# A deformable-convolution block on one core: VectorE's sums, differences and low parts each carry a wait of their own map, and ScalarE rounds them map by map

## The chip, the core and the metric

One core of a Trainium2 chip. The time is the device time of the whole kernel in microseconds (us). Engines are named as in the profile: PE (TensorE, matrix products), DVE (VectorE), ACT (ScalarE), POOL (GpSimd), SP (SyncE, which only issues transfers here).

## What is computed

The input `x` is (4, 128, 80, 80) in float32. The reference, cut to its core:

```python
out_normal = _conv(x, w_normal)
offset = concatenate([_conv(x, w_offx), _conv(x, w_offy)], axis=1)
out_x = _deform_conv(x, offset, w_dx)     # 9 taps, each pixel sampled bilinearly at its own offset
out_y = _deform_conv(x, offset, w_dy)     # the same samples, other weights
out = _conv(concatenate([out_normal, out_x, out_y], axis=1), w_fusion)
out = relu(_bn(out, ...bn1))
out = _bn(_conv(out, w_conv2), ...bn2)
return relu(out + x)
```

All convolutions are 3x3 over 128 channels (the fusion over 3 x 128).

## The kernel before

**Strips and steps.** Each image is cut into 10 strips of 8 rows (640 pixels); 40 strips in all, in a software pipeline of 44 steps. Step i works on several strips at once: it gathers and samples strip i (9 taps of 5 tiles of 128 pixels), makes the fusion's inputs of strip i-1, the fusion (job "F") of strip i-2, the second convolution (job "C") of strip i-4, and the normal convolution ("N") of strip i. What each engine does in a tap is written out by hand in program order; engines wait for each other by semaphores alone (`at_least` is a wait on the next instruction).

**Gather and sampling.** POOL issues one indirect DMA for each tile of each tap (L350): 45 a strip, 1800 in all, into 15 slots `cells`. A gather waits until VectorE has used its slot (`mixed_done`) and for a pacing semaphore that PE counts up. For each tap VectorE then makes five `mixed` (L756), ScalarE five `samp` (`left`, L535), VectorE five more operations on `samp` (L762), PE turns them into PSUM (`turned`, L431), ScalarE rounds them (`samp_hi`), and VectorE takes what is left (`samp_lo`, L708), whose first input lies in PSUM. In the first image the upper cells are scaled by ScalarE (`upper`).

**High and low parts.** Each float32 operand of a product goes through PE as a rounded part and the rest, in three products. So the inputs of the fusion exist three times: in float32 (`d_raw`, which the profile calls d_lo_f, since both share memory), rounded (`d_hi`, by ScalarE) and the rest (`d_lo`, by VectorE).

**The fusion's inputs.** The three maps (normal, x and y) of a strip lie in `raw`, written by ScalarE from PSUM at the end of the strip's own step (`n_out` counts the normal map's halves, `acc_out` those of the other two). In the next step VectorE forms, per map, the sums and differences of neighbouring rows (`sums`, after the second fusion group) and differences of rows two apart (`zs`, after the fourth), all by `combine` at L832. ScalarE rounds each set with one instruction for all three maps (`sums_high`, `zs_high`), and VectorE subtracts in `sums_low` and `zs_low` one or more taps later. After `zs`, VectorE forms the low part of the fusion's output (`mid`, L950), which needs ScalarE's `mid` of L667; ScalarE, after `zs_high`, saves two rows (`keep`), copies a border row of `mid`, and goes on to the next tap's `left`.

Of the kernel before, what the change touches and what calls it, by code (L numbers as in the profile page):

```python
# [17 lines left out]
ROWS = 8  # L18
# [120 lines left out]
def at_least(eng, sem, value):  # L139

    if isinstance(value, int) and value <= 0:
        return
    eng.wait_ge(sem, value)


def deform_block(nc, x, xflat, xpair, weights, bn, const, out):
    ctx = ExitStack()
    with ctx:
# [382 lines left out]
        def _(eng):  # L531
# [77 lines left out]

            def sums_high(s):  # L610

                at_least(eng, sums_done, 6 * s + 6)
                copy(d_hi[:, :, SUM_ROW:D_ROWS, 1:1 + W], d_raw[:, :, SUM_ROW:D_ROWS, 1:1 + W]).then_inc(sums_hi, 1)

            def zs_high(s):

                at_least(eng, zs_done, 7 * s + 7)
                copy(d_hi[:, :, 0:Z_ROWS - 1, 1:1 + W], d_raw[:, :, 0:Z_ROWS - 1, 1:1 + W]).then_inc(zs_hi, 1)
                at_least(eng, last_done, s)
                copy(keep[:], raw[:, :, ROWS - 2:ROWS, :]).then_inc(keep_done, 1)  # L620

            def step(i, par, fl):
                for k in range(TAPS):
# [21 lines left out]
                    for job, q in fl.done[k]:  # L645
# [10 lines left out]
                        if job == "F" and q == T - 1:  # L656
                            s = i - 2
                            if fl.mtop:
                                at_least(eng, mid_lo_done, s)
                                at_least(eng, c_done, 2 * (s - 2) + 2)  # L660
                                copy(mid[:, par, :, 0, 1:1 + W], mid[:, 1 - par, :, ROWS, 1:1 + W].bitcast(F32),
                                     scale=strip_const(s, 2)).then_inc(mtop_done, 1)
                            if fl.fuse:
                                at_least(eng, f_three, s + 1)
                                at_least(eng, f_four, s + 1)
                                at_least(eng, c_done, 2 * (s - 2) + 2)
                                eng.activation(mid[:, par, 0, 1:1 + ROWS, 1:1 + W], mid_f[:], ACT.Relu)\  # L667
                                    .then_inc(mid_hi_done, 1)
                            if fl.rows:
                                zs_high(i - 1)  # L670
                            if fl.mbot:
                                at_least(eng, mid_lo_done, s + 1 if fl.fuse else s)
                                at_least(eng, c_done, 2 * (s - 3) + 2)
                                copy(mid[:, 1 - par, :, SLOT_ROWS - 1, 1:1 + W], mid[:, par, :, 1, 1:1 + W].bitcast(F32),
                                     scale=strip_const(s - 1, 3)).then_inc(mbot_done, 1)
# [29 lines left out]
        def _(eng):  # L705
            def low(dst, src, hi):

                return eng.tensor_tensor(dst, src, hi.bitcast(F32), ALU.subtract)  # L708
# [121 lines left out]
            def combine(dst, a, b, op):  # L830

                return eng.scalar_tensor_tensor(out=dst, in0=a, scalar=1.0, in1=b, op0=ALU.mult, op1=op)  # L832

            def sums(s):

                at_least(eng, n_out, 2 * s + 2)
                at_least(eng, acc_out, 4 * s + 4)
                for g in range(3):
                    even, odd = (raw[:, g].rearrange("p (i z) w -> p i z w", z=2)[:, :, z, :] for z in range(2))
                    to = d_raw[:, g, :, 1:1 + W]  # L840
                    combine(to[:, SUM_ROW:SUM_ROW + PAIRS, :], even, odd, ALU.add).then_inc(sums_done, 1)
                    combine(to[:, DIFF_ROW:D_ROWS, :], odd, even, ALU.subtract).then_inc(sums_done, 1)

            def zs(s):

                for g in range(3):
                    to = d_raw[:, g, :, 1:1 + W]
                    combine(to[:, 1:HR, :], raw[:, g, 0:HR - 1, :], raw[:, g, 2:HR + 1, :], ALU.subtract).then_inc(zs_done, 1)
                    combine(to[:, HR:Z_ROWS - 1, :], raw[:, g, HR - 1:ROWS - 2, :], raw[:, g, HR + 1:ROWS, :],
                            ALU.subtract).then_inc(zs_done, 1)  # L850
                to = d_raw[:, :, :, 1:1 + W]
                if s % STRIPS:
                    at_least(eng, keep_done, s)
                    ins = combine(to[:, :, 0, :], keep[:, :, 1, :], raw[:, :, 1, :], ALU.subtract)
                else:
                    ins = eng.tensor_scalar(to[:, :, 0, :], raw[:, :, 1, :], -1.0, None, ALU.mult)
                ins.then_inc(zs_done, 1)

            def sums_low(s):

                at_least(eng, sums_hi, s + 1)
                for g in range(3):
                    for first in (SUM_ROW, DIFF_ROW):
                        rows = slice(first, first + PAIRS)
                        ins = low(d_lo[:, g, rows, 1:1 + W], d_raw[:, g, rows, 1:1 + W], d_hi[:, g, rows, 1:1 + W])
                ins.then_inc(sums_low_done, 1)

            def zs_low(s):

                at_least(eng, zs_hi, s + 1)  # L870
                for g in range(3):
                    for rows in (slice(0, HR), slice(HR, Z_ROWS - 1)):
                        ins = low(d_lo[:, g, rows, 1:1 + W], d_raw[:, g, rows, 1:1 + W], d_hi[:, g, rows, 1:1 + W])
                ins.then_inc(zs_low_done, 1)

# [20 lines left out]
            def step(i, par, fl):  # L896
                for k in range(TAPS):
# [21 lines left out]
                    for job, q in fl.done[k]:  # L919
# [18 lines left out]
                        if job == "F" and q == T - 1:  # L938
                            if fl.fuse:
                                at_least(eng, f_done, T * s + 4)  # L940
                                eng.scalar_tensor_tensor(out=mid_odd, in0=bank_rows, scalar=minus1[:], in1=mid_odd,
                                                         op0=ALU.mult, op1=ALU.add).then_inc(f_four, 1)
                            if fl.rows:
                                zs(i - 1)
                            if fl.fuse:
                                at_least(eng, mid_hi_done, s + 1)
                                for half in range(2):
                                    rows = slice(half * HR, half * HR + HR)
                                    to = slice(1 + half * HR, 1 + half * HR + HR)
                                    ins = eng.scalar_tensor_tensor(  # L950
                                        out=mid[:, par, 1, to, 1:1 + W], in0=mid_f[:, rows, :], scalar=0.0,
                                        in1=mid[:, par, 0, to, 1:1 + W].bitcast(F32),
                                        op0=ALU.max, op1=ALU.subtract)
                                ins.then_inc(mid_lo_done, 1)
# [72 lines left out]
```

## Time and profile before

| | us |
|---|---|
| median of 3 runs | 2672.19 |
| lowest, highest | 2653.64, 2672.3 |
| the profiled execution's own time | 2661.92 |
| its span, first to last instruction | 2660.1 |
| PE, DVE, ACT, POOL busy in the span | 2361.2, 2252.6, 1565.6, 2000.7 |

The profiled execution is one of its own, 10 us under the median. Busy is time with an instruction in the engine. A gather is counted as busy on POOL from its start to the end of its issuing; the data land later.

### The profile page before, as it was taken

What the parts mean: (1) busy time and instruction counts of PE and PEld (TensorE: products, weight loads), DVE (VectorE), ACT (ScalarE), POOL (GpSimd) and SP (SyncE); (2) the same over time, 40 slices, a digit from 0 to 9 for tenths busy, and PEclk for the clock granted to TensorE, in tenths of its full rate; (3) what the DMA queues carried; (4) which work ended last, traced back from release to release, by engine and by line L of the source; (5) the groups of instructions that cost most, each with busy time, mean ns of one, the idle gap of its engine ahead of it and who ended that gap; (6) DMA issues with size and microseconds to landing.
All of it is one profiled execution on the core that took longest, in us unless ns stands there. A gap on an engine that the chain in (4) does not pass through costs nothing.

```text
span 2660.1 us, 46973 instructions
## 1 busy us (share of the span) xinstructions
PE 2361.2 (89%) x15680; PEld 2323.2 (87%) x15680; DVE 2252.6 (85%) x5999; ACT 1565.6 (59%) x3577; POOL 2000.7 (75%) x1807
## 2 busy tenths in 40 slices
PE   3667899998999989989999999999989999899897
PEld 3567888998999989989899998998989988888897
DVE  5788888888998988988888898998888888888862
ACT  5777877877655555655555555555555555555531
POOL 7777777777777777777777777777777777777740
PEclk9879999999999999999999999999999999999999
DMA  7766777777777777777777777766666666666640
GB/s 223 214 213 211 241 229 222 227 226 222 220 226 241 220 227 232 228 233 233 233 231 240 239 238 225 234 206 206 200 205 195 207 197 204 198 196 206 194 126 25
DMA packets 179139, 564.89 MB, mean 212 GB/s; under 512 B 32721, under 2 KB 34129, under 8 KB 178769
## 3 DMA queue, kind: packets, MB, share of 16 engines
q0 software_dynamic: 144000, 471.97, 58.8%
q1 hardware_dynamic: 34896, 89.91, 9.6%
q8 instruction: 125, 2.05, 0.3%
q14 instruction: 118, 0.96, 0.1%
HBM read 527.41 MB, written 34.34 MB: 211 GB/s over the span
## 4 chain that ended last, share of the span: by engine, by line
DVE 38%; PE 26%; ACT 12%; DMA 11%; issue 9%; POOL 4%; ACTq 0%; DVEq 0%; POOLq 0%; SPq 0%
DVE mixed L756 9%; DMA cells<-slope_table,index 9%; DVE d_lo_f L832 6%; PE work L388 6%; PE work L391 5%; DVE d_lo L708 5%; PE work L394 5%; DVE samp L762 5%; DVE samp_lo L708 5%; ACT samp L535 4%; POOL cells L350 4%; ACT samp_hi L534 3%; DMA cells<-in_xpair,index 3%; PE turned L431 2%; PE acc L388 2%
## 5 line engine op out<-in xcount | busy, mean ns | idle before, releaser
L350 POOL DMA_INDIRECT cells<-slope_table,index x1350 | 1489.7, 1103 | 411.7 <-issue 208.8
L535 ACT ACTIVATE samp<-mixed,wgt 128x128 f32<-128x128 f32 x1800 | 649.1, 397 | 602.8 <-DVE mixed L756 600.0
L756 DVE SCALAR_TENSOR_TENSOR mixed<-cells,wgt 128x256 f32<-128x256 f32 x1350 | 575.6, 476 | 158.4 <-DMA cells<-slope_table,index 155.8
L350 POOL DMA_INDIRECT cells<-in_xpair,index x450 | 501.3, 1114 | 148.9 <-issue 86.3
L388 PE MATMUL work<-d_hi,w_hi 128*128 128x320 f32 x1440 | 480.9, 334 | 75.4 <-ACT off_s L534 73.6
L762 DVE SCALAR_TENSOR_TENSOR samp<-mixed,wgt,samp 128x128 f32<-128x128 f32 x1800 | 515.3, 345 | 29.8 <-ACT samp L535 29.3
L391 PE MATMUL work<-d_lo,w_hi 128*128 128x320 f32 x1440 | 464.4, 322 | 0.0
L394 PE MATMUL work<-d_hi,w_lo 128*128 128x320 f32 x1440 | 463.7, 322 | 0.0
L388 PE MATMUL acc<-samp_hi,w_hi 128*128 128x320 f32 x1440 | 451.3, 313 | 0.0
L391 PE MATMUL acc<-samp_lo,w_hi 128*128 128x320 f32 x1440 | 448.3, 311 | 0.0
L394 PE MATMUL acc<-samp_hi,w_lo 128*128 128x320 f32 x1440 | 447.3, 311 | 0.0
L431 PE MATMUL turned<-cst,samp 128*128 128x128 f32 x1800 | 264.5, 279 | 192.3 <-DVE samp_lo L708 173.9
L431 PEld LDWEIGHTS turned<-cst,samp 128*128 128x128 f32 x1800 | 213.6, 142 | 219.1 <-DVE samp L762 110.0
L388 PEld LDWEIGHTS work<-d_hi,w_hi 128*128 128x128 f32 x1440 | 282.3, 196 | 84.5 <-ACT off_s L534 82.2
L708 DVE TENSOR_TENSOR samp_lo<-turned,samp_hi 128x640 fp32r<-128x640 f32 x360 | 294.2, 817 | 47.7 <-ACT samp_hi L534 47.6
L391 PEld LDWEIGHTS work<-d_lo,w_hi 128*128 128x128 f32 x1440 | 283.7, 197 | 0.0
L394 PEld LDWEIGHTS work<-d_hi,w_lo 128*128 128x128 f32 x1440 | 283.2, 197 | 0.0
L534 ACT ACTIVATE d_hi<-d_lo_f 128x1920 fp32r<-128x1920 f32 (+2 forms) x120 | 153.2, 1277 | 213.0 <-DVE d_lo_f L832 207.2
L388 PEld LDWEIGHTS acc<-samp_hi,w_hi 128*128 128x128 f32 x1440 | 276.8, 192 | 0.0
L391 PEld LDWEIGHTS acc<-samp_lo,w_hi 128*128 128x128 f32 x1440 | 276.0, 192 | 0.0
L394 PEld LDWEIGHTS acc<-samp_hi,w_lo 128*128 128x128 f32 x1440 | 274.6, 191 | 0.0
L534 ACT ACTIVATE samp_hi<-turned 128x640 fp32r<-128x640 f32 x360 | 248.3, 690 | 20.5 <-PE turned L431 18.9
(86 smaller groups left out, 4198.5 us busy)
## 6 DMA issues: line engine op xcount, KB each, us to landing
cells<-slope_table,index POOLq DMA_INDIRECT x1350, 3.9
slope<-in_xpair SPq DMA_DIRECT2D x54, 384.0 KB, 5.3
slope_table<-slope SPq DMA_DIRECT2D x54, 384.0 KB, 4.1
x_raw<-in_xflat SPq DMA_DIRECT2D x40, 410.0 KB, 4.6
resid<-in_x SPq DMA_DIRECT2D x40, 320.0 KB, 5.2
out<-resid SPq DMA_DIRECT2D x40, 320.0 KB, 4.1
cells<-in_xpair,index POOLq DMA_INDIRECT x450, 3.9
w_lo_f<-in_weights SPq DMA_DIRECT2D x4, 576.0 KB, 8.6
```

The costliest lines, as they stand in the source:

```text
L350: eng.indirect_dma_start(out=cells[:, g, :], out_offset=None, in_=cell_rows, in_offset=bass.IndirectOffsetOnAxis(ap=index[:, par, j, k:k + ...
L388: ins = eng.matmul(dst, w_hi[:, w], hi, start=start, stop=False, skip_group_check=True)
L391: ins = eng.matmul(dst, w_hi[:, w], lo, start=False, stop=False, skip_group_check=True)
L394: return eng.matmul(dst, w_lo[:, w], hi, start=False, stop=stop, skip_group_check=True)
L431: ins = eng.transpose(turned[:, j * 128:(j + 1) * 128], samp[:, tp, j, :], ident)
L534: return eng.activation(dst, src, ACT.Copy)
L535: return eng.activation(dst, src, ACT.Copy, scale=scale)
L708: return eng.tensor_tensor(dst, src, hi.bitcast(F32), ALU.subtract)
L756: eng.scalar_tensor_tensor(out=both, in0=corner[:, g, :, 1, :], scalar=wgt[:, par, 1, 0, j, k:k + 1], in1=base, op0=ALU.mult, op1=ALU.add, ...
L762: eng.scalar_tensor_tensor(out=samp[:, tp, j], in0=mixed[:, tp, j, C:2 * C], scalar=wgt[:, par, 1, 1, j, k:k + 1], in1=samp[:, tp, j], op0 ...
L832: return eng.scalar_tensor_tensor(out=dst, in0=a, scalar=1.0, in1=b, op0=ALU.mult, op1=op)
```

## The change

Four edits. `sums` and `zs` put a wait on every one of their pieces, for the evacuation of the map that it reads, instead of one wait ahead of `sums`; `zs` does its operation on row 0 of all three maps first instead of last. ScalarE rounds sums and differences in three instructions, one for each map, each of which waits for its own map's pieces. `sums_low` and `zs_low` put a wait on each piece, for its own map's rounding. ScalarE's `mid` is made in two halves, and each half of VectorE's low part waits for its own.

```diff
             def sums_high(s):
-                at_least(eng, sums_done, 6 * s + 6)
-                copy(d_hi[:, :, SUM_ROW:D_ROWS, 1:1 + W], d_raw[:, :, SUM_ROW:D_ROWS, 1:1 + W]).then_inc(sums_hi, 1)
+                for g in range(3):
+                    at_least(eng, sums_done, 6 * s + 2 * g + 2)
+                    copy(d_hi[:, g, SUM_ROW:D_ROWS, 1:1 + W], d_raw[:, g, SUM_ROW:D_ROWS, 1:1 + W]).then_inc(sums_hi, 1)
             def zs_high(s):
-                at_least(eng, zs_done, 7 * s + 7)
-                copy(d_hi[:, :, 0:Z_ROWS - 1, 1:1 + W], d_raw[:, :, 0:Z_ROWS - 1, 1:1 + W]).then_inc(zs_hi, 1)
+                for g in range(3):
+                    at_least(eng, zs_done, 7 * s + 2 * g + 3)
+                    copy(d_hi[:, g, 0:Z_ROWS - 1, 1:1 + W], d_raw[:, g, 0:Z_ROWS - 1, 1:1 + W]).then_inc(zs_hi, 1)
...
-                                eng.activation(mid[:, par, 0, 1:1 + ROWS, 1:1 + W], mid_f[:], ACT.Relu)\
-                                    .then_inc(mid_hi_done, 1)
+                                for half in range(2):
+                                    eng.activation(mid[:, par, 0, 1 + half * HR:1 + half * HR + HR, 1:1 + W],
+                                                   mid_f[:, half * HR:half * HR + HR, :], ACT.Relu).then_inc(mid_hi_done, 1)
...
+            def evacuated(s, g):
+                if g == 0:
+                    at_least(eng, n_out, 2 * s + 2)
+                else:
+                    at_least(eng, acc_out, 4 * s + 2 * g)
             def sums(s):
-                at_least(eng, n_out, 2 * s + 2)
-                at_least(eng, acc_out, 4 * s + 4)
                 for g in range(3):
                     even, odd = (raw[:, g].rearrange("p (i z) w -> p i z w", z=2)[:, :, z, :] for z in range(2))
                     to = d_raw[:, g, :, 1:1 + W]
+                    evacuated(s, g)
                     combine(to[:, SUM_ROW:SUM_ROW + PAIRS, :], even, odd, ALU.add).then_inc(sums_done, 1)
+                    evacuated(s, g)
                     combine(to[:, DIFF_ROW:D_ROWS, :], odd, even, ALU.subtract).then_inc(sums_done, 1)
             def zs(s):
-                for g in range(3):
...
                 ins.then_inc(zs_done, 1)
+                for g in range(3):
+                    to = d_raw[:, g, :, 1:1 + W]
+                    evacuated(s, g)
...
+                    evacuated(s, g)
...
             def sums_low(s):
-                at_least(eng, sums_hi, s + 1)
                 for g in range(3):
                     for first in (SUM_ROW, DIFF_ROW):
                         rows = slice(first, first + PAIRS)
+                        at_least(eng, sums_hi, 3 * s + g + 1)
...
             def zs_low(s):
-                at_least(eng, zs_hi, s + 1)
                 for g in range(3):
                     for rows in (slice(0, HR), slice(HR, Z_ROWS - 1)):
+                        at_least(eng, zs_hi, 3 * s + g + 1)
...
-                                at_least(eng, mid_hi_done, s + 1)
                                 for half in range(2):
...
+                                    at_least(eng, mid_hi_done, 2 * s + half + 1)
```

On VectorE, after the fourth fusion group of a step late in the program, this stands before (d_lo_f is `d_raw`; what stands in brackets is what the instruction waits for):

```order
L941 SCALAR_TENSOR_TENSOR mid_f<-work,minus,mid_f 128x4x80 [waits f_done]
L832 SCALAR_TENSOR_TENSOR d_lo_f<-raw 128x3x80 x6
L832 SCALAR_TENSOR_TENSOR d_lo_f<-keep,raw 128x3x80 [waits keep_done]
L950 SCALAR_TENSOR_TENSOR mid<-mid_f,mid 128x4x80 [waits mid_hi_done]
L950 SCALAR_TENSOR_TENSOR mid<-mid_f,mid 128x4x80
```

and now:

```order
L835 SCALAR_TENSOR_TENSOR d_lo_f<-keep,raw 128x3x80 [waits keep_done]
L835 SCALAR_TENSOR_TENSOR d_lo_f<-raw 128x3x80 [waits n_out] x2
L835 SCALAR_TENSOR_TENSOR d_lo_f<-raw 128x3x80 [waits acc_out] x4
L963 SCALAR_TENSOR_TENSOR mid<-mid_f,mid 128x4x80 [waits mid_hi_done] x2
```

The row-0 operation went from the end of the chain to its start, and each of the nine instructions waits; their number and shapes are the same. The sums two taps earlier likewise have a wait on each of six.

On ScalarE, at the same place of a step, this stands before:

```order
L535 ACTIVATE mid<-mid,cst 128x2x80 [waits c_done,mid_lo_done]
L667 ACTIVATE mid<-mid_f 128x8x80 [waits c_done,f_four,f_three]
L534 ACTIVATE d_hi<-d_lo_f 128x3x7x80 [waits zs_done]
L534 ACTIVATE keep<-raw 128x480 [waits last_done]
L535 ACTIVATE mid<-mid,cst 128x2x80 [waits c_done,mid_lo_done]
L535 ACTIVATE samp<-mixed,wgt 128x128 [waits mixed_done,samp_turned]
```

and now:

```order
L535 ACTIVATE mid<-mid,cst 128x2x80 [waits c_done,mid_lo_done]
L670 ACTIVATE mid<-mid_f 128x4x80 [waits c_done,f_four,f_three]
L670 ACTIVATE mid<-mid_f 128x4x80
L534 ACTIVATE d_hi<-d_lo_f 128x7x80 [waits zs_done] x3
L534 ACTIVATE keep<-raw 128x480 [waits last_done]
L535 ACTIVATE mid<-mid,cst 128x2x80 [waits mid_lo_done]
L535 ACTIVATE samp<-mixed,wgt 128x128 [waits mixed_done,samp_turned]
```

One rounding became three that each wait for a part of VectorE's chain, and one `mid` became two; nothing on ScalarE moved past anything else. PE's, POOL's and SP's programs are the same in both kernels.

## Rows read from the trace of the kernel before

**Rows 1.** The page's first part: busy us (share of the span) xinstructions.
```profile
PE 2361.2 (89%) x15680; PEld 2323.2 (87%) x15680; DVE 2252.6 (85%) x5999; ACT 1565.6 (59%) x3577; POOL 2000.7 (75%) x1807
```
**Rows 2.** Groups on POOL: count | busy us, mean ns | idle us before, releasers.
```profile
L350 POOL DMA_INDIRECT cells<-slope_table,index x1350 | 1489.7, 1103 | 411.7 <-issue 208.8 <-DVE mixed L756 83.2 <-PE work L388 74.0
L350 POOL DMA_INDIRECT cells<-in_xpair,index x450 | 501.3, 1114 | 148.9 <-issue 86.3 <-DVE mixed L756 29.3 <-PE acc L388 12.4
```
**Rows 3.** Waits on VectorE: us in total, times, longest us.
```profile
DVE mixed L756 <- DMA cells<-slope_table,index: 155.8, 196, 2.7
```
**Rows 4.** Timeline of POOL around a `zs`: start us, us [idle before].
```profile
1052.35 0.95 POOL L350 DMA_INDIRECT cells<-slope_table,index  x1 [0.30 <-issue]
1053.60 3.14 POOL L350 DMA_INDIRECT cells<-slope_table,index  x1 [0.30 <-issue]
1057.04 1.68 POOL L350 DMA_INDIRECT cells<-slope_table,index  x1 [0.30 <-PE work L388]
```
**Rows 5.** Timeline of VectorE, same stretch (runs of one kind are merged, x count).
```profile
1052.81 1.99 DVE L832 SCALAR_TENSOR_TENSOR d_lo_f<-raw 128x240 f32<-128x240 f32 x6
1054.72 0.40 DVE L832 SCALAR_TENSOR_TENSOR d_lo_f<-keep,raw 128x240 f32<-128x240 f32 x1
1055.04 0.88 DVE L950 SCALAR_TENSOR_TENSOR mid<-mid_f,mid 128x320 fp32r<-128x320 f32 x2
1055.85 2.06 DVE L756 SCALAR_TENSOR_TENSOR mixed<-cells,wgt 128x256 f32<-128x256 f32 x5
1057.91 1.53 DVE L762 SCALAR_TENSOR_TENSOR samp<-mixed,wgt,samp 128x128 f32<-128x128 f32 x5
```
**Rows 6.** Timeline of ScalarE, same stretch.
```profile
1055.15 1.62 ACT L534 ACTIVATE d_hi<-d_lo_f 128x1680 fp32r<-128x1680 f32 x1 [1.44 <-DVE d_lo_f L832]
...
1057.49 1.56 ACT L535 ACTIVATE samp<-mixed,wgt 128x128 f32<-128x128 f32 x5
```
**Rows 7.** Timeline of POOL beside two `sums`.
```profile
1038.68 1.22 POOL L350 DMA_INDIRECT cells<-slope_table,index  x1 [0.30 <-issue]
...
1097.87 3.29 POOL L350 DMA_INDIRECT cells<-slope_table,index  x1 [0.30 <-PE work L388]
1101.47 1.68 POOL L350 DMA_INDIRECT cells<-slope_table,index  x1 [0.30 <-PE work L388]
```
**Rows 8.** Timeline of VectorE at the same two `sums`.
```profile
1037.79 2.49 DVE L832 SCALAR_TENSOR_TENSOR d_lo_f<-raw 128x320 f32<-128x320 f32 x6
...
1097.86 2.49 DVE L832 SCALAR_TENSOR_TENSOR d_lo_f<-raw 128x320 f32<-128x320 f32 x6
1100.27 2.06 DVE L756 SCALAR_TENSOR_TENSOR mixed<-cells,wgt 128x256 f32<-128x256 f32 x5
1102.52 1.52 DVE L762 SCALAR_TENSOR_TENSOR samp<-mixed,wgt,samp 128x128 f32<-128x128 f32 x5 [0.19 <-ACT samp L535]
```
**Rows 9.** Timeline of POOL, VectorE, ScalarE after an early `zs`.
```profile
227.69 2.99 POOL L350 DMA_INDIRECT cells<-in_xpair,index  x1 [0.31 <-PE acc L388]
...
226.49 2.06 DVE L756 SCALAR_TENSOR_TENSOR mixed<-cells,wgt,mixed 128x256 f32<-128x256 f32 x5
228.47 1.40 DVE L762 SCALAR_TENSOR_TENSOR samp<-mixed,wgt,samp 128x128 f32<-128x128 f32 x5
...
227.82 1.56 ACT L535 ACTIVATE samp<-mixed,wgt 128x128 f32<-128x128 f32 x5
```
**Rows 10.** Timeline of POOL: first and last long gathers, and the last of all.
```profile
141.39 2.38 POOL L350 DMA_INDIRECT cells<-in_xpair,index  x1 [0.30 <-issue]
144.07 1.67 POOL L350 DMA_INDIRECT cells<-in_xpair,index  x1 [0.30 <-PE acc L388]
...
2508.66 1.68 POOL L350 DMA_INDIRECT cells<-slope_table,index  x1 [0.30 <-DVE mixed L756]
...
2553.86 2.29 POOL L350 DMA_INDIRECT cells<-slope_table,index  x1 [0.30 <-issue]
2560.63 1.13 POOL L350 DMA_INDIRECT cells<-slope_table,index  x1 [0.30 <-issue]
```

More of the change, by code:

```diff
@@ L840, in sums @@
                     to = d_raw[:, g, :, 1:1 + W]
+                    evacuated(s, g)
                     combine(to[:, SUM_ROW:SUM_ROW + PAIRS, :], even, odd, ALU.add).then_inc(sums_done, 1)
+                    evacuated(s, g)
                     combine(to[:, DIFF_ROW:D_ROWS, :], odd, even, ALU.subtract).then_inc(sums_done, 1)
             def zs(s):
-                for g in range(3):
[L847 to L850, printed above, removed]
                 to = d_raw[:, :, :, 1:1 + W]
@@ L857, in zs @@
                 ins.then_inc(zs_done, 1)
+                for g in range(3):
+                    to = d_raw[:, g, :, 1:1 + W]
+                    evacuated(s, g)
+                    combine(to[:, 1:HR, :], raw[:, g, 0:HR - 1, :], raw[:, g, 2:HR + 1, :], ALU.subtract)\
+                        .then_inc(zs_done, 1)
+                    evacuated(s, g)
+                    combine(to[:, HR:Z_ROWS - 1, :], raw[:, g, HR - 1:ROWS - 2, :], raw[:, g, HR + 1:ROWS, :], ALU.subtract)\
+                        .then_inc(zs_done, 1)
             def sums_low(s):
-                at_least(eng, sums_hi, s + 1)
                 for g in range(3):
```

## The prediction

> **What bounds the kernel now.** The page first: PE is busy for 89% of the span, VectorE for 85%, POOL for 75% [rows 1]. By that PE is the bound. It isn't, and the groups on POOL show why: 1,800 gathers take 1489.7 + 501.3 = 1991.0 us, and POOL is idle before them for 411.7 + 148.9 = 560.6 us [rows 2], 0.31 us each. In the timeline that idle time is 0.30 us before every gather [rows 4, 7, 10], whoever is named as its releaser: it is what lies between two gathers, and not a wait. So from the first gather to the last, which starts at 2560.63 [rows 10], POOL never waits for VectorE or PE: their semaphores have long been raised. The other side of it is that VectorE waits for landed cells, 196 times, 155.8 us in all [rows 3]. The time is therefore the sum of 1,800 gathers and their 0.30, plus what comes after the last. Whatever saves time on another engine and leaves the gathers as they are only makes VectorE wait longer for cells. The question for each edit is what it does to the length of a gather.
>
> An undisturbed gather takes 0.95 [rows 4]. The 1,800 take 1991.0 - 1800 x 0.946 = 288 us more. Where it goes is seen when POOL's timeline is laid beside VectorE's. A gather starts at 1053.60, inside the chain of `zs`, and takes 3.14, 2.19 too long [rows 4]; it ends at 1056.74. VectorE's chain of six `zs`, the row-0 operation and two `mid` runs without a gap from 1052.81, and the first `mixed` starts at 1055.85 [rows 5]; 0.89 later the gather is done. So it was **held by the chain**, not by one instruction: the boundaries between the nine did not let it in, the start of the `mixed` did. It is the same at `sums`: the gather of 1097.87, 0.01 after the first sum, takes 3.29 and ends 0.89 after the first `mixed` of 1100.27 [rows 7, 8]. I counted 58 gathers that were held by `zs` (38, 83.1 us too long in sum) or `sums` (20, 42.1 us), the first at 141.39, the last at 2553.86 [rows 10].
>
> Each is followed, 0.30 after its end, by one that starts 0.01 after the fourth `mixed` (five `mixed` of 0.48 take 2.06 from the first start to the last end, so they start 0.396 apart, and 1055.85 + 3 x 0.396 = 1057.04), and which takes 1.68 instead of 0.95 [rows 4, 5]. It too is held past the next boundary. It comes free when VectorE's chain has its first gap: five `mixed` end at 1055.85 + 5 x 0.396 = 1057.83, and `samp` starts at 1057.91 [rows 5], since ScalarE's `samp` began only at 1057.49 [rows 6]. After `sums` the gap is 0.19, put down to ScalarE's samp [rows 8]. Of these **followers** there are 52 with 0.72 to 0.74 too much, from 144.07 to 2508.66 [rows 10], 38.0 us in sum.
>
> **The change, part by part.** *Waits of VectorE's pieces.* The evacuations that `sums` and `zs` wait for were done in the step before, and the roundings that the low parts wait for a tap before, so every added wait but those on `mid` is met when it is reached. Instructions with a met wait follow each other as closely as those without: row 0, which has one, starts 0.32 after the last `zs` has (1054.72 to 1055.04 for its successor), the six `zs` 1.91 / 6 = 0.32 apart [rows 5]. Cost: 0. Whether they let a gather in is the dispute below. The nearest rows say no: of the boundaries that held the gather of 1053.60, the one before row 0 and the one before the first `mid` already had an instruction with a met wait behind them, and it was let in at neither [rows 4, 5].
>
> *The order in `zs`.* Row 0 goes first; the seventh operation ends where it did. The chain of nine stays whole. Cost 0; its queue on VectorE is the same nine instructions.
>
> *ScalarE by maps.* Before, the rounding of `zs` starts at 1055.15, after the seventh operation, and takes 1.62 [rows 6]. Now two thirds are done by then, and the last third takes some 0.54. Everything behind it in ScalarE's queue (`keep`, the border row, the five `samp`, `samp_hi`) moves up by 1.08. For `sums` it is two thirds of a rounding that is longer still. The extra instructions lie where ScalarE sat idle (1.44 before this one [rows 6]). By itself it saves nothing, since POOL is the bound.
>
> *What the earlier `samp` triggers.* `samp` on ScalarE starts at about 1056.41 in place of 1057.49; the first is done well before 1057.83, and each of the others follows a `mixed`. So VectorE's gap of 0.08 (0.19 after `sums`) **closes**, and the next place at which the chain lets the follower in is `samp_lo`, whose first input is in PSUM. The trace of before has this case. At an early strip, where ScalarE has no border row to copy, its `samp` starts at 227.82, 1.33 after the first `mixed` of 226.49 (in the later strip it is 1.64), VectorE's `samp` starts at 228.47 = 226.49 + 5 x 0.396 without a gap, and the follower of 227.69 takes 2.99 [rows 9]. So a follower goes from 1.68 to 2.99, +1.31; 52 of them make **+68 us** on the engine that bounds. The ends of this term: 0, if the samples let it in as the gap did, and 52 x 1.31 plus what more `sums` are hit (20 more x 2.3 = +46); if only followers of `zs` change (33), +43. I take 68, since 2.99 is the very case.
>
> *The tail.* After 2560.63 [rows 10] no gather is left, and what the last strips save counts: one rounding two thirds earlier, 1.08. I take -1; ends 0 and -3.
>
> Sum: 2661.92, the profiled execution's own time, + 68 - 1 = **2729 us**. That execution is 10 under the median of the runs, 2672.19, so the ratio (1.025) would make 2739 of the median; I keep 2729, and the range takes in both.
>
> **A rule against it.** The gather of 1053.60 was held over more than five VectorE instructions, 0.32 to 0.40 each [rows 4, 5]. The Trainium skill (SBUF — State Buffer, Who interferes with whom) states an exclusive lock on the port pair that VectorE and GpSimd share, held for the full instruction, and infers that descriptor generation, which needs the write interface, is not stalled by an instruction that merely reads two SBUF inputs. By that rule a gap more or less changes nothing and the sum would be 2661; the trace disagrees with it by 2.19 us in this one gather.
>
> **Rivals.** *The waits break the chain (faster).* Each boundary with a waiting instruction would let a gather in. For it: one that starts inside the sums of 1037.79, at 1038.68, takes 1.22 [rows 7, 8], so a boundary can let one in; chains of `mixed` and `samp`, which all wait, hold gathers less often than `zs`, which held nearly every one that started in it. Against it: the two boundaries above, and the five waiting `samp` of rows 9. Price: the 58 fall from 2.16 too long to 0.27, -110; the followers, no longer in step, from 0.73 to 0.27, -24; together 2661.92 - 134 = 2528 at the end where all of POOL's gain counts. But PE is busy for 2361 of 2660 and would stop it earlier; half of the gain gives 2595. So 2528 to 2640, with 2595 in the middle. It decides if the gathers that start in `zs` come out under 1.3.
>
> *The gap doesn't matter (no change).* Boundaries let followers in as they do others, by the rule above or because the phase of the gather against VectorE is another after the change: 52 x 0, so 2661, with 2645 to 2695 for `sums` that are held more or less often (each 2.3).
>
> *The change does not do what it says* in one part: the evacuation waits split nothing, since the maps are long evacuated. That belongs to all three.
>
> **How the numbers follow.** Followers held: 0.45, with 2700 to 2750. Waits break the chain: 0.32. No change: 0.23. The range must keep out no more than 0.2: 2570 to 2745 leaves out the lower third of the second case (0.11) and the top of the first (0.05). Within 1% of 2672, about what a measurement of this kernel can tell from no change (its runs differ by 0.7%), is 2645 to 2699: the third case but 0.02, and 0.03 of the first. So faster 0.33, same 0.24, slower 0.43.
>
> **What would show it.** On POOL the gap of 0.30 stays everywhere. If I am right, its mean gather goes from 1.106 to 1.143, gathers that start in `zs` still take about 3, and their followers 2.99 instead of 1.68, with no gap on VectorE before `samp`. ScalarE's rounding ends 0.6 after VectorE's last piece, not 1.7. Gathers of 0.95 to 1.25 inside `zs`, and a mean below 1.06, would mean that the waits break the chain. A POOL that waits (idle above 0.30) would mean that another engine has become the bound, and all of the sum would be wrong.

## The result and the profile after

The changed kernel takes 2891.32 us in the median of 4 runs (2886.11 to 2897.78), the kernel before 2669.56 beside it. The ratio is 1.0845, 95% interval 1.0793 to 1.0898: **slower by 8.5%**; the two medians are 222 us apart. The prediction had slower as the likeliest side, at 2729 us with a range to 2745. The side came out, and so did the mechanism that was forecast, but that is only a third of the loss.

The profiled execution took 2886.12 us, 224 more than that of before. The page's first part and the groups on POOL, to be laid beside [rows 1, 2]:

```profile
PE 2430.1 (84%) x15680; PEld 2378.8 (82%) x15680; DVE 2240.0 (78%) x5999; ACT 1616.5 (56%) x3777; POOL 2230.3 (77%) x1807
...
L350 POOL DMA_INDIRECT cells<-slope_table,index x1350 | 1672.4, 1239 | 411.4 <-issue 245.0
...
L350 POOL DMA_INDIRECT cells<-in_xpair,index x450 | 548.2, 1218 | 146.1 <-issue 84.3
```

POOL's idle time before the gathers is 411.4 + 146.1 = 557.5 us, as before, and in the timeline it is still 0.30 or 0.31 before each gather that is shown here. Only the gathers are longer: 1672.4 + 548.2 = 2220.6 us instead of 1991.0. Over 1800 x 0.946 that is 517.8 us too much instead of 288.2, **+230 us, which is the whole loss** (the span grew by 224). VectorE waits longer for cells, as it must when another engine is the bound (us in total, times, longest us; the first line answers to [rows 3]):

```profile
DVE mixed L759 <- DMA cells<-slope_table,index: 387.0, 328, 3.9
...
DVE samp L765 <- ACT samp L535: 27.1, 25, 2.5
...
DVE samp_lo L711 <- ACT samp_hi L534: 19.0, 52, 1.3
```

It waits less for ScalarE. The two lines for ScalarE's `samp` and `samp_hi` before the change:

```profile
DVE samp_lo L708 <- ACT samp_hi L534: 47.6, 132, 2.3
...
DVE samp L762 <- ACT samp L535: 29.3, 62, 2.5
```

Now one stretch of POOL, from a `sums` on, beside which the next two views stand (start us, us [idle before]). It answers to the two rows of 1097.87 and 1101.47 in [rows 7]:

```profile
1326.31 2.51 POOL L350 DMA_INDIRECT cells<-slope_table,index  x1 [0.30 <-issue]
1329.12 3.00 POOL L350 DMA_INDIRECT cells<-slope_table,index  x1 [0.30 <-DVE mixed L759]
1332.43 3.29 POOL L350 DMA_INDIRECT cells<-slope_table,index  x1 [0.31 <-PE acc L388]
1336.02 1.28 POOL L350 DMA_INDIRECT cells<-slope_table,index  x1 [0.30 <-issue]
```

VectorE, the same stretch:

```profile
1325.50 2.49 DVE L835 SCALAR_TENSOR_TENSOR d_lo_f<-raw 128x320 f32<-128x320 f32 x6
1327.91 2.06 DVE L759 SCALAR_TENSOR_TENSOR mixed<-cells,wgt 128x256 f32<-128x256 f32 x5
1329.90 1.39 DVE L765 SCALAR_TENSOR_TENSOR samp<-mixed,wgt,samp 128x128 f32<-128x128 f32 x5
1331.21 0.81 DVE L711 TENSOR_TENSOR samp_lo<-turned,samp_hi 128x640 fp32r<-128x640 f32 x1
1331.94 0.54 DVE L947 SCALAR_TENSOR_TENSOR mid_f<-work,scale,mid_f 128x320 f32<-128x320 f32 x1
1332.40 2.49 DVE L711 TENSOR_TENSOR d_lo<-d_lo_f,d_hi 128x320 fp32r<-128x320 f32 x6
1334.81 1.66 DVE L759 SCALAR_TENSOR_TENSOR mixed<-cells,wgt 128x256 f32<-128x256 f32 x4
```

ScalarE, the same stretch:

```profile
1326.42 2.35 ACT L534 ACTIVATE d_hi<-d_lo_f 128x640 fp32r<-128x640 f32 x3 [2.77 <-DVE d_lo_f L835]
1328.67 1.74 ACT L535 ACTIVATE samp<-mixed,wgt 128x128 f32<-128x128 f32 x5
1330.32 0.69 ACT L534 ACTIVATE samp_hi<-turned 128x640 fp32r<-128x640 f32 x1
```

Three gathers in a row are held. The first starts inside `sums` and is let in when `mixed` starts, as before. The second, the follower, starts at 1329.12, 0.02 after the fourth `mixed`, and takes 3.00 instead of 1.68: VectorE goes from `mixed` to `samp` to `samp_lo` without a gap, and the gather ends 0.91 after the start of `samp_lo`. That much was forecast. But the third is new: it starts at 1332.43, 0.03 after the first **low part**, and takes 3.29. It is held through all six and ends 0.91 after the `mixed` of 1334.81.

In the kernel before, the low parts hold nothing. The same views of it after the `zs` of [rows 4, 5]; first VectorE:

```profile
1059.67 0.82 DVE L708 TENSOR_TENSOR samp_lo<-turned,samp_hi 128x640 fp32r<-128x640 f32 x1 [0.23 <-ACT samp_hi L534]
1060.41 2.28 DVE L708 TENSOR_TENSOR d_lo<-d_lo_f,d_hi 128x320 fp32r<-128x320 f32 x6
1062.61 1.66 DVE L756 SCALAR_TENSOR_TENSOR mixed<-cells,wgt 128x256 f32<-128x256 f32 x4
```

And POOL:

```profile
1060.28 0.94 POOL L350 DMA_INDIRECT cells<-slope_table,index  x1 [0.30 <-issue]
1061.53 0.94 POOL L350 DMA_INDIRECT cells<-slope_table,index  x1 [0.30 <-issue]
1062.78 1.13 POOL L350 DMA_INDIRECT cells<-slope_table,index  x1 [0.30 <-issue]
```

The gather of 1061.53 starts in the low parts and takes 0.94, and so does that of 1060.28, which starts beside `samp_lo` and runs into them. The difference ahead of them is one entry in brackets: VectorE sat idle for 0.23 before `samp_lo`, waiting for ScalarE's `samp_hi`. After the change `samp_hi` is done at 1330.32 + 0.69 = 1331.01, before VectorE asks at 1331.21, and the idle time is gone. Over the whole run VectorE waited 132 times for `samp_hi` before the change and 52 times after it.

I sorted the gathers of both traces by the VectorE instruction beside which they start, and took those as held that pass more than one boundary. What they take over 0.946, in us:

| gathers | before | after |
|---|---|---|
| held, starting at a `mixed` (the followers) | 63, 56.4 us | 67, 132.4 us |
| held, starting at a low part | 1 of 124, 1.9 us | 71 of 87, 135.8 us |
| all others (`zs` and `sums` among them) | 229.9 us | 249.6 us |
| sum | 288.2 us | 517.8 us |

So of the +230 the followers are +76, the low parts +134, the rest +20.

### The profile page after: what moved, and what is told of

Read it like the earlier page. It is cut to its first block, busy times and chain, and to the rows that moved or that the text cites. A ratio compares the mean times of both kernels' runs of the same rounds, so it can differ in the third digit from the quotient of the medians.

```text
span 2884.2 us, 47133 instructions
## 1 busy us (share of the span) xinstructions
PE 2430.1 (84%) x15680; PEld 2378.8 (82%) x15680; DVE 2240.0 (78%) x5999; ACT 1616.5 (56%) x3777; POOL 2230.3 (77%) x1807
## 4 chain that ended last, share of the span: by engine, by line
PE 43%; DMA 21%; DVE 16%; POOL 8%; issue 7%; ACT 5%; POOLq 0%; ACTq 0%; DVEq 0%; SPq 0%
DMA cells<-slope_table,index 17%; PE work L388 10%; PE work L391 9%; PE work L394 9%; POOL cells L350 8%; DVE mixed L759 5%; PE turned L431 4%; DMA cells<-in_xpair,index 4%; DVE samp L765 4%; PE acc L388 3%; PE acc L391 3%; PE acc L394 3%; DVE samp_lo L711 3%; PE work L373 2%; DVE d_lo L711 1%
## 5 line engine op out<-in xcount | busy, mean ns | idle before, releaser
L350 POOL DMA_INDIRECT cells<-slope_table,index x1350 | 1672.4, 1239 | 411.4 <-issue 245.0
L535 ACT ACTIVATE samp<-mixed,wgt 128x128 f32<-128x128 f32 x1800 | 663.0, 399 | 844.7 <-DVE mixed L759 838.9
L759 DVE SCALAR_TENSOR_TENSOR mixed<-cells,wgt 128x256 f32<-128x256 f32 x1350 | 588.2, 478 | 389.5 <-DMA cells<-slope_table,index 387.0
L350 POOL DMA_INDIRECT cells<-in_xpair,index x450 | 548.2, 1218 | 146.1 <-issue 84.3
L431 PE MATMUL turned<-cst,samp 128*128 128x128 f32 x1800 | 277.4, 288 | 325.6 <-DVE samp_lo L711 296.6
L765 DVE SCALAR_TENSOR_TENSOR samp<-mixed,wgt,samp 128x128 f32<-128x128 f32 x1800 | 506.0, 344 | 27.4 <-ACT samp L535 27.1
L388 PE MATMUL work<-mid,w_hi 128*128 128x320 f32 x720 | 248.0, 344 | 13.4 <-ACT mid L535 9.1
L535 ACT ACTIVATE mixed<-cells,wgt 128x256 f32<-128x256 f32 x450 | 199.4, 500 | 98.8 <-DMA cells<-in_xpair,index 97.2
```

The source lines that it names most:

```text
L350: eng.indirect_dma_start(out=cells[:, g, :], out_offset=None, in_=cell_rows, in_offset=bass.IndirectOffsetOnAxis(ap=index[:, par, j, k:k + ...
L388: ins = eng.matmul(dst, w_hi[:, w], hi, start=start, stop=False, skip_group_check=True)
L431: ins = eng.transpose(turned[:, j * 128:(j + 1) * 128], samp[:, tp, j, :], ident)
L535: return eng.activation(dst, src, ACT.Copy, scale=scale)
L759: eng.scalar_tensor_tensor(out=both, in0=corner[:, g, :, 1, :], scalar=wgt[:, par, 1, 0, j, k:k + 1], in1=base, op0=ALU.mult, op1=ALU.add, ...
L765: eng.scalar_tensor_tensor(out=samp[:, tp, j], in0=mixed[:, tp, j, C:2 * C], scalar=wgt[:, par, 1, 1, j, k:k + 1], in1=samp[:, tp, j], op0 ...
```

## The experiments

Theories to be told apart: the hold at the low parts comes (a) from the new waits or increments on them; (b) from the phase: the longer follower puts the next gather onto the first low part; (c) from VectorE's lost idle time before `samp_lo`, that is, from ScalarE's earlier rounding. The expectations of the first eight were written before (c) was formed; in those of the ninth and tenth, theory 1 is (c) and theory 2 is (b). All ratios are to the kernel before, run beside it.

**1. The changed kernel, low parts waiting once per chain.**

```diff
-                        at_least(eng, sums_hi, 3 * s + g + 1)
+                at_least(eng, sums_hi, 3 * s + 3)
...
```

> The changed kernel, with one wait ahead of sums_low and of zs_low each (for all three maps' roundings) in place of a wait on every piece. In the changed kernel 71 gathers that start in a chain of low parts are held for 135.8 us, against 1 before. If the waits of the low parts hold gathers, these fall back to 20 to 25 us and the time to 2886 - 110 = about 2775 (2740 to 2790), with the longer followers (gathers of 2.99) still there. If it is only that gathers now start in step with the low parts because the followers end later, nothing changes: 2875 to 2900.

2892.16 us, ratio 1.0778 (1.0735 to 1.082); 74 gathers are held at low parts, 143.4 us. Taking the waits away gains nothing.

**2. The kernel before, with a wait ahead of each low part.**

```diff
-                at_least(eng, sums_hi, s + 1)
                 for g in range(3):
...
+                        at_least(eng, sums_hi, s + 1)
```

> The kernel before, with nothing but a wait (already met) on each of the twelve low parts of a strip in place of one ahead of each six. If a wait on an instruction holds gathers: the 50 gathers that started in low parts and lost 0.2 us each lose 1 to 2.3, +70 us or more with their followers, 2720 to 2790. If waits do nothing and only the step of the gathers counts: no change, 2650 to 2680.

2679.39 us, ratio 0.9992 (0.9969 to 1.0016): no change.

**3. The kernel before, with one increment per chain of `sums` and `zs`** in place of one per piece:

```diff
-                    combine(to[:, SUM_ROW:SUM_ROW + PAIRS, :], even, odd, ALU.add).then_inc(sums_done, 1)
+                    combine(to[:, SUM_ROW:SUM_ROW + PAIRS, :], even, odd, ALU.add)
...
```

> The kernel before, with one semaphore increment after each chain of sums and zs in place of one on each piece, so that five of six sums and all six zs carry no semaphore operation at all. If any semaphore operation on an instruction, an increment too, holds gathers: the 58 held ones fall from 2.16 us too long to 0.3 and their followers go, 2528 to 2610. If only waits hold, or neither: no change, 2650 to 2685.

2678.02 us, ratio 0.9999 (0.9979 to 1.0019): pieces with no semaphore at all hold gathers as before (38 at `zs`, 22 at `sums`).

**4. The kernel before, with an increment on each low part:**

```diff
-                ins.then_inc(sums_low_done, 1)
+                        low(...).then_inc(sums_low_done, 1)
...
```

> The kernel before, with an increment on each of the twelve low parts in place of one after each six; no wait added. If any semaphore operation holds gathers: 2720 to 2790, as with the waits. If only waits hold, or only the step of the gathers counts: no change, 2650 to 2685.

2683.0 us, ratio 1.0014 (0.9982 to 1.0045). Theory (a) is dead: met waits and increments neither hold a gather nor let one in.

**5. The kernel before, with ScalarE's rounding map by map** and row 0 first, which it needs; VectorE's waits stay as they were.

```diff
-                at_least(eng, sums_done, 6 * s + 6)
-                copy(d_hi[:, :, SUM_ROW:D_ROWS, 1:1 + W], d_raw[:, :, SUM_ROW:D_ROWS, 1:1 + W]).then_inc(sums_hi, 1)
+                for g in range(3):
+                    at_least(eng, sums_done, 6 * s + 2 * g + 2)
+                    copy(d_hi[:, g, SUM_ROW:D_ROWS, 1:1 + W], d_raw[:, g, SUM_ROW:D_ROWS, 1:1 + W]).then_inc(sums_hi, 1)
...
```

> The kernel before, with ScalarE's rounding of sums and zs map by map and row 0 first (which the counts of zs need), and nothing else: VectorE's waits are those of before but for the counts, and mid is one instruction. If ScalarE's earlier samp closes the gap on VectorE, followers (gathers after a held one) take 2.99 and the next gather starts with the first low part and is held for 3.29: as the changed kernel, 2860 to 2910. If VectorE's many waits are needed for it: 2660 to 2700.

2893.65 us, ratio 1.0841 (1.0796 to 1.0885): all of the slowdown, with 74 gathers held at low parts.

**6. The changed kernel with the rounding whole again** (the same lines, reversed); all of VectorE's new waits, row 0 first and the halves of `mid` stay:

> The changed kernel, with ScalarE's rounding of sums and zs in one instruction for all maps again; VectorE's waits on every piece, row 0 first and the two halves of mid stay. If the earlier samp is the cause: the gap returns, followers take 1.68, 2660 to 2700. If the waits on sums and zs or the halves of mid are the cause: 2860 to 2910.

2667.28 us, ratio 1.0003 (0.9983 to 1.0023). Five and six together: ScalarE's split is the cause, and the rest of the change is worth nothing that these runs can tell from noise.

**7. The changed kernel with a one-column memset on VectorE** between the five `mixed` and the five `samp` of every tap. `lone` is used in the experiments after this one too; its wait is for the memset before, and long met.

```diff
+        def lone(eng):
+            at_least(eng, broken, breaks[0])
+            breaks[0] += 1
+            eng.memset(spare[:], 0.0).then_inc(broken, 1)
...
                     ).then_inc(mixed_done, 1)
+                lone(eng)
                 for j in range(TILES):
```

> The changed kernel, with a memset of one column of a spare tile on VectorE between the five mixed and the five operations on samp of every tap (360 in all, of 0.06 to 0.1 us each). It reads nothing, so a chain of instructions with two SBUF inputs is broken there. If what closed is the gap that let followers in: followers take 1.7 or less, the gathers held at low parts lose their step, and the time falls by about 200 to 2650 to 2710. If only an idle VectorE lets a gather in: no change or the memsets' own 22 us, 2880 to 2920.

2801.18 us, ratio 1.0508 (1.0449 to 1.0566). The expectation missed. The followers are back at 1.68 (94 gathers held at `mixed`, 68.7 us), but 74 gathers are still held at low parts, 139.0 us. POOL of this run, with a `sums` low chain at 1082.66 and a `zs` low chain at 1097.57, its VectorE below it:

```profile
1082.66 3.29 POOL L358 DMA_INDIRECT cells<-slope_table,index  x1 [0.30 <-PE work L396]
1086.26 1.68 POOL L358 DMA_INDIRECT cells<-slope_table,index  x1 [0.30 <-PE work L396]
...
1094.27 1.67 POOL L358 DMA_INDIRECT cells<-slope_table,index  x1 [0.30 <-DVE mixed L767]
1096.24 1.02 POOL L358 DMA_INDIRECT cells<-slope_table,index  x1 [0.30 <-issue]
1097.57 2.59 POOL L358 DMA_INDIRECT cells<-slope_table,index  x1 [0.30 <-issue]
```

```profile
1095.31 1.13 DVE L774 SCALAR_TENSOR_TENSOR samp<-mixed,wgt,samp 128x128 f32<-128x128 f32 x4
1096.36 0.81 DVE L719 TENSOR_TENSOR samp_lo<-turned,samp_hi 128x640 fp32r<-128x640 f32 x1
1097.10 2.24 DVE L719 TENSOR_TENSOR d_lo<-d_lo_f,d_hi 128x320 fp32r<-128x320 f32 x6
```

The gather of 1097.57 starts 0.47 after the first low part and still is held to the end (2.59). In the kernel before, 124 gathers start all over the low parts and one is held. That speaks against theory (b), the phase; the ninth and tenth experiments settle it. What the two kernels differ in here is the idle time ahead of `samp_lo`: 0.23 there, none here. VectorE waited for `samp_hi` 132 times before the change; in this experiment it is 57 times. That is where theory (c) was formed.

**8. The kernel before with six memsets per strip:** after the first and second map of `sums`, after each map of `zs`, after row 0.

```diff
                     combine(to[:, DIFF_ROW:D_ROWS, :], odd, even, ALU.subtract).then_inc(sums_done, 1)
+                    if g < 2:
+                        lone(eng)
...
                             ALU.subtract).then_inc(zs_done, 1)
+                    lone(eng)
...
                 ins.then_inc(zs_done, 1)
+                lone(eng)
```

> The kernel before, with such a memset after the first two maps of sums, after each map of zs and after row 0 (six a strip, 240 in all). If it lets gathers in: the 58 that lost 2.16 each lose at most the 0.8 of one pair, and their followers start elsewhere, together -80 to -110 us of gathers: 2550 to 2600, faster than both kernels. If only an idle VectorE lets a gather in: 2660 to 2700.

2583.88 us, ratio 0.9682 (0.9644 to 0.9721), **faster** than both. No gather is held through `zs` any more, where 38 were (the longest that starts there takes 1.34), and `sums` hold for 14.0 us instead of 42.1. A memset opens the chain. An instruction with only one input in SBUF doesn't do as much: in the changed kernel `samp_lo` and `mid_f`, each with its other input in PSUM, stand straight ahead of the low parts that hold.

**9. The changed kernel with VectorE made to wait again before `samp_lo`**, on the two taps per strip where low parts follow: there ScalarE's `samp_hi` waits for VectorE's third `samp`. This was the test of (c), as everything else in the program is as in the changed kernel.

```diff
             def samples_high(n, tp, late=False):
                 at_least(eng, samp_turned, n + 1)
+                if late:
+                    at_least(eng, samp_done, TILES * (n + 1) + 3)
...
```

> The changed kernel, in which ScalarE's samp_hi waits for VectorE's third samp of the tap on the taps where a chain of low parts follows, so that VectorE again has to wait a little before samp_lo, as it did for 0.23 us in the kernel before. Nothing else is altered. Theory 1 (a gather is held over a chain only when VectorE has come to it without any idle for six instructions or more; the wait of 0.23 us before samp_lo kept the low chains open, and the split closed it): the 71 gathers held at low parts, 136 us of excess, fall to a handful; the time falls by 100 to 140 us to 2750 to 2790 us. Theory 2 (the low chains hold because the follower before puts the next gather on the first low part): the followers are not touched, the holds stay, 2870 to 2910 us; a longer wait on VectorE can only add.

2777.43 us, ratio 1.0428 (1.0389 to 1.0468). No gather is held at a low part any more. POOL and VectorE of this run, a follower and the low chain behind it:

```profile
1097.54 2.99 POOL L350 DMA_INDIRECT cells<-slope_table,index  x1 [0.30 <-DVE mixed L761]
1100.83 1.22 POOL L350 DMA_INDIRECT cells<-slope_table,index  x1 [0.30 <-issue]
1102.35 1.14 POOL L350 DMA_INDIRECT cells<-slope_table,index  x1 [0.30 <-issue]
```

```profile
1098.32 1.39 DVE L767 SCALAR_TENSOR_TENSOR samp<-mixed,wgt,samp 128x128 f32<-128x128 f32 x5
1100.00 0.82 DVE L713 TENSOR_TENSOR samp_lo<-turned,samp_hi 128x640 fp32r<-128x640 f32 x1 [0.29 <-ACT samp_hi L534]
1100.74 2.24 DVE L713 TENSOR_TENSOR d_lo<-d_lo_f,d_hi 128x320 fp32r<-128x320 f32 x6
```

The follower is as long as in the changed kernel, 2.99, and the gather behind it starts 0.09 after the first low part, in about the phase of the one that took 3.29 there. Here it takes 1.22. Giving VectorE its wait **back takes 110 us off the gathers** (517.8 to 407.8 in the table below; the 136 of the low holds, less 26 in gathers that start there and now wait for one boundary). By theory (b) it could only have added time.

**10. The changed kernel with a memset just before `samp_lo`** on the same taps:

```diff
+                        if fl.rows and (("F", 2) in fl.done[k] or ("N", 0) in fl.done[k]):
+                            lone(eng)
                         samples_low(n + 1, 1 - tp)
```

> The changed kernel with one memset of one column on VectorE just before samp_lo on the taps where a chain of low parts follows. Theory 1 with the addition that a memset counts as an idle does (it starts the count of six anew; samp_lo, perhaps mid_f, and then the low parts are the first instructions after it): the holds at low parts go, 2750 to 2790 us. Theory 1 where only a true idle counts: a memset of some 0.25 us before samp_lo lets one gather in there and no more, the low holds stay, 2860 to 2900 us. Theory 2 (phase): the memset moves the phase by a quarter of a microsecond, holds stay in part, 2830 to 2900 us.

2740.35 us, ratio 1.0282 (1.0257 to 1.0306), 10 us under the range of theory 1, and no gather is held at a low part. A memset two or three instructions ahead of the chain does what the idle time does, and costs no wait. Here theory (b) falls for good: 27 gathers start within 0.05 us of the first low part and none is held, where in the changed kernel 32 of 36 at that phase were.

**11. The changed kernel with both memsets**, those of the seventh and of the tenth experiment:

> The changed kernel with both memsets: between the five mixed and the five samp of every tap (which alone gave 2801 us), and before samp_lo where low parts follow. If the slowdown of the change is the sum of two kinds of holds, the followers (76 us) and the low chains (134 us), and each memset takes one of them away, the time comes back to that of the kernel before or a little under it: 2640 to 2700 us. If the low holds don't depend on what stands before samp_lo: as with the first memset alone, 2790 to 2810 us.

2624.62 us, ratio 0.9848 (0.982 to 0.9876), 15 us under the expected range. The two kinds of holds, taken away one each, are all of the slowdown and more: adding what the seventh (1.0508) and the tenth (1.0282) gain over the changed kernel (1.0845) gives 0.9945. The rest is a side effect that was not forecast: 21 gathers are held at `zs`, where the seventh still has 38 and the tenth 37.

**12. The version of the eighth with one memset more** after the third `mixed` of each tap that follows a chain:

```diff
                     ).then_inc(mixed_done, 1)
+                    if broke and j == 2:
+                        lone(eng)
```

> The faster version (the kernel before with six memsets per strip in the sums, the zs and after row 0, 2584 us), and one memset more after the third mixed of each tap that follows a chain (four per strip). There 27 gathers still waited 43 us at mixed and 28 waited 32 us at samp. If GpSimd's gathers still set the time: 30 to 60 us less, 2525 to 2555 us. If TensorE, which is busy for 90% at a clock of 0.98 there, sets the time by now: no change, 2575 to 2590 us. If the memsets, some 0.25 us each on a VectorE that is busy for 87%, set it: slower, 2590 to 2620 us.

2556.05 us, ratio 0.9609 (0.9586 to 0.9633), the fastest of all, 1 us above the lowest of the expected ranges. GpSimd's gathers still set the time, but with little to spare: 31 of them now wait for more than the 0.30, 19 us in sum, against 13 and 4 us in the kernel before. They take:

```profile
L358 POOL DMA_INDIRECT cells<-slope_table,index x1350 | 1390.7, 1030 | 416.5 <-issue 203.5
...
L358 POOL DMA_INDIRECT cells<-in_xpair,index x450 | 473.3, 1052 | 158.3 <-issue 83.3
```

**The account over all of them.** Gathers' time by the two groups, what is over 1702.8, and the span without that:

| kernel | span | gathers | too long | span without it |
|---|---|---|---|---|
| before | 2660.1 | 1991.0 | 288.2 | 2371.9 |
| after | 2884.2 | 2220.6 | 517.8 | 2366.4 |
| 5, rounding by maps | 2894.1 | 2227.7 | 524.9 | 2369.2 |
| 7, memset after `mixed` | 2798.3 | 2132.8 | 430.0 | 2368.3 |
| 9, wait before `samp_lo` | 2775.9 | 2110.6 | 407.8 | 2368.1 |
| 10, memset before `samp_lo` | 2754.3 | 2084.0 | 381.2 | 2373.1 |
| 11, both memsets | 2628.1 | 1958.8 | 256.0 | 2372.1 |
| 8, six memsets | 2581.8 | 1905.2 | 202.4 | 2379.4 |
| 12, more | 2549.1 | 1864.0 | 161.2 | 2387.9 |

The five left out (1 to 4 and 6) lie between 2367.3 and 2371.7 in the last column. That column stays within 22 us while the span moves by 345: what the gathers take too long accounts for the differences in time to within a per cent. TensorE's granted clock is lower in the slower kernels (0.966 before, 0.936 after, 0.974 in the twelfth), but that leaves the column as it is.

## Why the prediction was off

- **POOL as the bound, 0.30 between gathers**: right, through every kernel of the table, but for 4 us of real waits in the kernel before and up to 19 in the others.
- **Waits of VectorE's pieces, the order in `zs`: 0**: right. Experiment 6 has all of them and takes what the kernel before takes. The rival *the waits break the chain*, which had 0.32, falls with it: as many gathers are held by `zs` as before (38), and experiments 2 to 4 show no effect of a wait or an increment anywhere.
- **ScalarE by maps moves `samp` up**: right. `sums` ends at 1325.50 + 2.49 = 1327.99 and the rounding at 1326.42 + 2.35 = 1328.77, 0.8 later; for `zs` it is 0.7, where the text said 0.6.
- **The followers, +68**: right. 61 gathers that start at a `mixed` now take 2.85 or more, where the text had 52, and the term measured +76. The rival *the gap doesn't matter* falls with it: the gather of 1329.12 waited over six starts of instructions, the fifth `mixed` and the five `samp`, and was let in at the seventh. The Trainium skill (SBUF — State Buffer, Who interferes with whom), on whose rule that rival leaned, gives a lock for the length of one instruction; by this gather the rule does not hold here.
- **The tail, -1**: from the last gather's end to the end of the span it is 95.8 instead of 98.4, -2.5, inside the bounds given.
- **The sum, 2661.92 + 68 - 1: the step that failed.** The mean gather went to 2220.6 / 1800 = 1.234 us, not 1.143. In the paragraph on what the earlier `samp` triggers, only the gap before `samp` was followed. The paragraph before it says that everything behind the rounding moves up by 1.08, *the five `samp`, `samp_hi`*; but what waits for `samp_hi` was not asked. It is `samp_lo`, the last or last but one instruction ahead of the low parts, and VectorE's 0.23 there closes as well. That turned the low chains, which had held one gather, into chains that hold 71: +134 us, the larger part of the loss. The bounds of the term (0 to 114) were of the followers and of `sums` alone, so the range ended at 2745. With it the sum would have been 2661.92 + 76 + 134 - 1 = 2871, 15 under the execution.
- Behind that lies a cause named too narrowly. The prediction had a gather held by a chain of pieces without a gap, and read *gap* as the one place where the gather is let in. The runs show that a gap also keeps open what comes after it, for some six instructions, and that whether `zs` and `sums` hold depends on what runs ahead of them. Why the chip does so stays open.

The case of [rows 9], which the prediction took as *the very case*, already held the difference. VectorE and POOL of the kernel before, just behind those rows:

```profile
230.00 0.82 DVE L708 TENSOR_TENSOR samp_lo<-turned,samp_hi 128x640 fp32r<-128x640 f32 x1
230.74 1.52 DVE L708 TENSOR_TENSOR d_lo<-d_lo_f,d_hi 128x320 fp32r<-128x320 f32 x4
...
230.99 1.04 POOL L350 DMA_INDIRECT cells<-in_xpair,index  x1 [0.30 <-issue]
```

The five `samp` end at 228.47 + 1.40 = 229.87 and `samp_lo` starts at 230.00: 0.13 of idle time, too little to stand in brackets in the view. The gather of 230.99, 0.25 into the low parts, takes 1.04. So the case bore out the longer follower and did not bear on what happens without any gap.

## What to carry to other kernels

When an engine's wait disappears, ask not only what starts earlier but what the wait was protecting: here 0.23 us of idle time on an engine that was idle for 15% of the span kept six instructions from locking out the engine that set the time. Find what sets the time by a sum that must come out the same over several variants (here span less the gathers' excess), and not by busy shares, by which TensorE was the bound throughout. Where GpSimd's indirect DMAs run beside long chains of VectorE instructions with two inputs in SBUF, a one-column memset every few instructions is worth a try: six of them per strip made this kernel 3.2% faster, and some ten 3.9%.

## What the runs showed of the hardware

- **When a chain holds a gather.** Over the traces of the nine kernels without memsets I counted the gathers that start in `sums`, `zs` or low parts with two or more pieces still to come, and how many VectorE instructions had run one into the other ahead of the one beside which they start, since VectorE's last idle time (over 0.15 us). At six or fewer, 0 of 629 were held past the next boundary; at seven or more, 749 of 797 were. Experiments 7 and 10 are outside this count and follow it when a memset is taken like an idle time: 0 of 154 and 179 of 189. That also settles a row that the prediction gave to the waits: the gather of 1038.68 in [rows 7] is let in inside `sums`, since VectorE had sat idle for 1.54 before the `samp_lo` of 1036.13, five instructions ahead.
- Chains of `mixed` hold less often: in the kernel before, 238 gathers started at one of the first three `mixed` after seven or more such instructions, and 237 were not held past the next boundary. Why these differ was not tried. Time since the idle does not sort the gathers as the count does: the held ones start 2.67 us or more after it, and fourteen that start 2.9 to 3.3 us after it, with six instructions ahead, were let in. Whether instructions with an input in PSUM count among the seven is not shown.
- **A memset of one column ends a hold.** It costs next to nothing: the instructions on its two sides start as far apart as they do without it, within 0.01 us at the median of the 360 of experiment 7, and not the 0.25 that two of the expectations gave it. By the same page of the Trainium skill a VectorE instruction with at most one input in SBUF doesn't contend with GpSimd; experiment 8 agrees, where gathers are let in at memsets, and so does the changed kernel, where the gather of 1329.12 ends 0.91 after the start of `samp_lo`. That a memset also keeps open what comes after it is shown by the tenth, and that `samp_lo` does not, by the changed kernel's low parts.
- Waits that are met and increments cost nothing measurable here: ratios 0.9992, 0.9999, 1.0014 and 1.0003 (experiments 2, 3, 4 and 6), with every interval inside 0.5%.
